# Moving the second norm of tile 3 one step ahead in VectorE's program

## What was changed

Of the second norms of a group, those of tiles 0 and 1 stand behind z of step 3, as before. Those of tiles 2 and 3 both stand behind z of step 4, where tile 3's stood behind z of step 5. A norm is three operations of VectorE: r, s and r plus x1.

```diff
-            SECOND_NORM_AT = {3: (0, 1), 4: (2,), 5: (3,)}
+            SECOND_NORM_AT = {3: (0, 1), 4: (2, 3)}
             LAST_NORM_AT = 4
```

## What the kernel has to compute

```python
x = x + ((u * y) @ Wo + bo)          # u = silu(norm(x) @ Wu + bu), y = v convolved
t = x as (64, 196, 512) tokens
n = (t - mean) / sqrt(var + 1e-5)    # the second norm, over the 512 channels
# a, b, c, d: the four members of each 2 x 2 block (two tokens x two channels) of n
ll = (a + b + c + d) * 0.5           # the other three bands stay as they are
h = gelu(interpolate(ll, 512) @ fc1.T + b1)
ll_new = h @ fc2.T + b2
t = t + inverse_haar(ll_new, lh, hl, hh)
```

## The kernel as it stood

| | |
|---|---|
| median of 3 runs | 3035.29 us (3027.98 to 3037.73) |
| profiled execution, its own time | 3029.06 us |
| its span | 3027.2 us |
| TensorE busy | 2813.6 us, 93% |
| VectorE busy | 1946.5 us, 64% |
| ScalarE busy | 1000.9 us, 33% |
| GpSimd busy | 346.6 us, 11% |
| mean granted TensorE clock | 0.969 |

### One profiled run, no edit

How to read it: one execution, slowest core, us unless ns; L and a number is a source line. 1 busy time by engine, 2 the same in 40 slices (tenths; PEclk the granted TensorE clock), 3 DMA queues, 4 the chain that set the end, 5 groups by cost and what they waited for, 6 DMA issues and landing times.

```text
span 3027.2 us, 50408 instructions
## 1 busy us (share of the span) xinstructions
PE 2813.6 (93%) x17050; PEld 2411.8 (80%) x17050; DVE 1946.5 (64%) x3798; ACT 1000.9 (33%) x1901; POOL 346.6 (11%) x303
## 2 busy tenths in 40 slices
PE   8999999999777886899999999999999999999998
PEld 6767877777667775778888888888888888888888
DVE  3466556565676776576666666666766666666774
ACT  5233333333222222323333333333333333333333
POOL 2021011010100000011111111111111111111110
PEclk9999999999888998899999999999999999999997
DMA  3356676767698888532222222232222222222220
GB/s 131 139 158 172 179 197 169 197 182 204 168 275 250 250 273 258 198 112 83 82 73 69 69 69 69 82 93 74 70 69 79 84 73 69 69 69 69 81 58 22
DMA packets 327544, 385.22 MB, mean 127 GB/s; under 512 B 89185, under 2 KB 239457, under 8 KB 321966
## 3 DMA queue, kind: packets, MB, share of 16 engines
q1 hardware_dynamic: 204154, 281.08, 30.7%
q10 hardware_dynamic: 123284, 102.79, 12.8%
HBM read 221.20 MB, written 162.53 MB: 127 GB/s over the span
## 4 chain that ended last, share of the span: by engine, by line
PE 41%; DVE 11%; issue 3%; POOL 1%; ACT 1%; SPq 0%; DMA 0%; DVEq 0%; ACTq 0%; POOLq 0%
PE work L1018 20%; PE acc L1018 11%; PE ffn L1018 9%; DVE zh L1255 3%; DVE u L1252 2%; DVE s L1201 2%; DVE r L1197 2%; POOL s L987 1%; DVE zl L1257 1%; ACT u L1139 1%; PE ffn L1043 0%; SPq L938 0%; DVE r L1203 0%; DMA x<-in_fc_wT 0%; DMA x<-w_scratch 0%
## 5 line engine op out<-in xcount | busy, mean ns | idle before, releaser
L752 DVE STREAM_TRANSPOSE T<-xt 128x672 f32<-128x672 f32 x448 | 344.4, 840 | 131.1 <-PE psB L780 118.9
L1139 ACT ACTIVATE u<-work,bu 128x512 f32<-128x512 f32 (+1 forms) x200 | 136.1, 681 | 846.4 <-PE work L1018 795.0
L1287 DVE TENSOR_TENSOR hl<-hf,hh 128x256 fp32r<-128x256 f32 (+1 forms) x400 | 168.3, 421 | 325.8 <-ACT hh L1159 325.8
L1018 PE MATMUL work<-xth,wu_hi 128*128 128x512 f32 (+1 forms) x800 | 315.1, 394 | 10.2 <-DVE xtl L1184 10.2
L1018 PE MATMUL acc<-wo_hi,zh 128*128 128x512 f32 x784 | 313.2, 399 | 10.4 <-DVE zl L1257 10.4
L598 PE MATMUL psVA<-wv_hi,xthA 128*128 128x512 f32 x784 | 320.8, 409 | 0.0
L1018 PE MATMUL work<-xtl,wu_hi 128*128 128x512 f32 (+1 forms) x800 | 314.3, 393 | 0.0
L1018 PE MATMUL work<-xth,wu_lo 128*128 128x512 f32 (+1 forms) x800 | 314.1, 393 | 0.0
L598 PE MATMUL psVA<-wv_lo,xthA 128*128 128x512 f32 x784 | 312.3, 398 | 0.0
L598 PE MATMUL psVA<-wv_hi,xtlA 128*128 128x512 f32 x784 | 311.7, 398 | 0.0
L1018 PE MATMUL acc<-wo_hi,zl 128*128 128x512 f32 x784 | 311.4, 397 | 0.0
(11 more groups left out here) (133 smaller groups left out, 5649.4 us busy)
## 6 DMA issues: line engine op xcount, KB each, us to landing
y_scratch<-yB ACTq DMA_DIRECT2D x128, 392.0 KB, 8.9
xA<-in_x SPq DMA_DIRECT2D x98, 256.0 KB, 3.4
xt_scratch<-xtA SPq DMA_DIRECT2D x98, 256.0 KB, 3.5
xt<-xt_scratch SPq DMA_DIRECT2D x24, 1024.0 KB, 7.6
x<-in_x SPq DMA_DIRECT2D x24, 1024.0 KB, 5.0
out<-r SPq DMA_DIRECT2D x24, 1024.0 KB, 5.2
y<-y_scratch SPq DMA_DIRECT2D x232, 98.0 KB, 2.6
xt<-rel_kernel SPq DMA_DIRECT2D x256, 74.5 KB, 9.1
```

The costliest lines, as they stand in the source:

```text
L752: tr = nc.vector.transpose(turned[:, :, jj], windows)
L1018: mm = nc.tensor.matmul(out, a[p], b[q], start=(first and i == 0), stop=(last and i == 2))
L1139: nc.scalar.activation(u[:, m % 2, 0:n], work[m % 2][:, 0:n], ACT.Silu, bias=bu[:, m:m + 1]).then_inc(u_ready, 1)
L1287: nc.vector.tensor_tensor(hl[:, m % HR, 0:pairs], hf[:, m % 2, 0:pairs], hh[:, m % HR, 0:pairs].bitcast(F32), ALU.subtract).then_inc(hl_re ...
```

## Timing with the edit

About level: a run takes 0.46% less time than it did.

| | before | after |
|---|---|---|
| median | 3034.12 us (9 runs, 3026.86 to 3040.71) | 3019.43 us (9 runs, 3011.93 to 3025.34) |
| profiled execution's span | 3027.2 us | 3012.8 us |

The ratio is 0.9954, with a 95% interval of 0.9936 to 0.9972: faster by 0.46%, 14.7 us by the medians. The two spans differ by 14.4 us.

What follows compares the result with a forecast made beforehand. TensorE was taken to set the time. Starting the product with z of step 5 0.90 us earlier in each of 24 groups saves 21.6 us, from 3035.3 to about 3014 us, range 3002 to 3026 (8 chances in 10).

Steps and rivals of the forecast that it cites:

- That TensorE waited at the transposes for tile 3's norm, and that this wait would go: In the groups, TensorE's 1.69 us gap awaits GpSimd's second sum, behind tile 3's norm; moved earlier, the sum ends in time.
- That a new wait for z of step 5 takes its place: Behind the transposes, ending at 2340.32, TensorE waits some 0.8 us for z's first half, ready at 2341.11.
- The size, 0.90 us in each of 24 groups, 21.6 us: The product with z of step 5 starts at 2341.11 in place of 2342.01, saving 21.6 us over 24 groups.
- That at most the wait of 38.8 us can go: Upper bound on the gain: TensorE's whole wait for the pooled sums, 38.8 us in 24 groups.
- That nothing is given back later: VectorE has slack behind step 6, so none of the gain should be lost later; no size given.
- The way to a slower kernel, z held back by GpSimd for 2 us more than in the copied stretch: GpSimd's sum and bias addition delay z of step 5 to 2343.1; 1.1 us lost a group, about 3061 us; slower 0.06.

## Afterwards

### Why the prediction was right

The kernel got faster because TensorE, which sets the time in the groups, lost less time once a group: a stall that cost 1.95 us in front of the transposes of the pooled sums became one of 1.35 us behind them, group after group, and the profiled span fell by 14.4 us. Both figures are distances to the period of a group without any stall, 67.97 us, which the kernel before reached (2988.3 us in place of 3029.3) when only its transposes were put behind the product with z of step 5.

- **That TensorE waited at the transposes for tile 3's norm, and that this wait would go: right.** The profile had 38.8 us of it before and has none after. GpSimd's second sum, expected 0.59 us ahead of TensorE, ended at 2330.26 with TensorE free from 2330.71 on.
- **That a new wait for z of step 5 takes its place: right.** The prediction copied the stretch of VectorE one step earlier in the same group, two norms and then z with GpSimd's work beside them, 6.99 us from the first norm to the first half of z. It took 6.96 us. The copy carried the operations that GpSimd holds up (1.40, 0.96 and 1.27 us in place of 0.42, 0.42 and 0.29), which a sum of undisturbed durations would have left out.
- **The size, 0.90 us in each of 24 groups, 21.6 us: too high by a half.** It was 0.60 us a group. The median fell by 14.7 us, to 3019.4 us, where 3014 had been forecast with a range of 3002 to 3026. The term that was mis-sized is where the product with z started before. The prediction took the end of the transposes that the profile shows, 2341.35 + 0.66 = 2342.01, but the product had started at 2341.76, since TensorE's matmuls overlap: 0.25 us a group, 6 us in all. The other 0.05 are the 0.03 us by which the product started later than forecast and the 0.03 by which its matmuls ran longer after the stall. The Trainium skill says in Perfetto Trace Analysis, Tensor Engine Instruction (MATMUL, LD_WEIGHTS), that the end time shown for a TensorE instruction is worked out from its size and is not observed; the trace agrees in that the next matmul's start lies 0.25 us ahead of the shown end. The count was a little high too: in the last of the 24 places, a group of two tiles, the old wait was 0.38 us and no new one came.
- **That at most the wait of 38.8 us can go: too low a bound.** With the transposes put behind the product, in the kernel before, the time fell by 41 us and the period by 1.95 us where the shown wait is 1.69: a stall costs more than the idle time that the profile shows.
- **That nothing is given back later: right.** The idle times of TensorE explain the difference of the spans to 0.1 us (38.8 - 24.5 against 14.4), and the granted clock was 1.00 from 1355 to 2900 us in both kernels.
- **The way to a slower kernel, z held back by GpSimd for 2 us more than in the copied stretch: it did not come.** The first half of z was 0.03 us earlier than in that stretch. The change did make a kernel slower in another way: where TensorE takes the product with z ahead of the transposes, there is no old wait to win, and the same change of VectorE's order took that kernel from 2988.3 to 3034.3 us.

The new stall is made of the norm's length and of GpSimd together. In the changed kernel with GpSimd's bias addition of tile 2 cut from 512 to 16 columns (the rest of it left out), VectorE's half sums took 0.43 us in place of 1.40 and the period fell by 0.98 us. With all the work done but the last operation of tile 3's norm put behind z, the stall was gone and the kernel took 2983.5 us.

### What to carry to other kernels

When an operation moves ahead of another on an engine off the critical path, write down in what order the bounding engine asks for the two results: the change is worth the old wait less the new one, and it turned from 15 us gained to 46 us lost when only TensorE's order was another. Copy durations from a stretch of the same trace with the same neighbours, and take what a matmul delays from start to start, not from the ends that the profile shows. Where only a part of a block has a reader that waits, only that part has to stand early: with one of tile 3's three operations left behind z, both waits were gone.

### What the runs showed of the hardware

- VectorE's half sums, u times y and cast, when they start while a GpSimd addition is running, end only about when that addition does: in the changed kernel the half sums started at 2327.55 beside an addition that runs to 2328.66, and ended at 2328.95, and they took 0.43 us when that addition was cut to 16 columns. The bigger operation r plus x1, which never starts behind a running addition here, took 0.69 us all 96 times in the changed kernel: in the group shown it started at 2328.98, 0.04 us ahead of GpSimd's sum. So who starts first matters more here than how large the operation is. The Trainium skill, SBUF — State Buffer, Who interferes with whom, says that a VectorE instruction with two inputs in SBUF contends with a GpSimd instruction that reads SBUF, that one in a 2-port mode, which a cast can enter, contends with GpSimd too, and that the order of issue decides who is blocked; the trace agrees for the half sums and for u times y, and for the cast it shows the hold-up (1.25 us in place of 0.29) but not the mode.
- It goes both ways: in the kernel with the last operation of the norm moved, u times y started at 2314.26, ahead of GpSimd's sum at 2314.42, and took 0.41 us, and the sum took 0.86 us; where the sum starts 0.04 us behind r plus x1, an operation of 0.69 us, it takes 1.24 us. So GpSimd's shown time holds waiting too.
- A stall costs TensorE a little more than its gap. Without any stall (the kernel with the last operation of the norm moved) the four transposes are shown with 0.60 us and the product starts 0.36 us behind their start; behind the stall of the kernel before it is 0.66 and 0.41. The first matmul of the product takes 0.48 us behind the transposes in both, where the later ones take 0.39 to 0.40, so that part is not the stall's; where TensorE stood idle for 1.47 us right behind u, the next matmul took 0.50 us.
